# First unit's split queries and keys through DRAM in two halves of the rows

## What was changed

In unit 0, the store of natural to DRAM is cut into rows 0 to 63 and rows 64 to 127, for K and for Q. The transfers into the stacks are cut likewise into two of the four row pairs each; a transfer that was one is two, of half the bytes. The first halves have semaphores of their own, and steps 0 to 3 of unit 0 wait for these alone; step 4 waits for the rest. The low parts of the two jobs are taken by VectorE instead of GpSimd. PLAN and EVENTS, which set the order of all instructions of the kernel, have new numbers; shown are the entries of unit 0 and those up to its first scores (entries behind them are left out), and then the whole code.

```diff
--- before
+++ after
 PLAN = {
-    0: dict(at=7.4838, lead=10.58, rows=1.69, attend=[5.4, 6.83], normal=[4.7879, 7.5842, 9.136]),
+    0: dict(at=-3.6768, lead=10.58, rows=1.69, attend=[5.4198, 6.83], normal=[4.1512, 7.5842, 9.2236]),
...
 EVENTS = [
-    (-86.235, "ctx_load", 0), (-85.789, "x", 0), (-85.69, "WL", "w0"), (-81.405, "WS", "w0", 1), (-74.4659, "mask_load", 0),
-    (-73.4796, "onehot", 0, 0), (-67.5514, "stacks", 0), (-66.793, "split_ctx", 0), (-52.7664, "consts", 0), (-51.6583, "WS", "w0", 0),
-    (-50.6653, "onehot", 0, 1), (-50.3297, "split_x", 0), (-47.9769, "onehot", 0, 3), (-47.0042, "onehot", 0, 2), (-42.5653, "norm_mask", 0),
-    (-39.119, "J", 0, "K"), (-38.717, "J", 0, "Q"), (-37.7242, "stacks", 1), (-35.0727, "norm0", 0), (-28.3946, "ones", 1),
-    (-27.2688, "onehot", 1, 0), (-25.2955, "stack", 0, "K"), (-25.1836, "WS", "w0", 2), (-24.5496, "J", 0, "V"), (-20.2331, "onehot", 1, 2),
-    (-19.5369, "onehot", 1, 1), (-14.6547, "stack", 0, "Q"), (-10.4746, "mask", 0), (-9.0435, "J", 1, "K"), (-7.7545, "onehot", 1, 3),
-    (-7.1709, "WL", "k1"), (-5.0134, "J", 1, "Q"), (-2.0736, "norm_sum", 0, 0), (0.056, "norm_sum", 0, 1), (2.236, "norm_sum", 0, 2),
+    (-95.0966, "ctx_load", 0), (-85.0937, "x", 0), (-83.7927, "mask_load", 0), (-83.6917, "WL", "w0"), (-80.7437, "WS", "w0", 1),
+    (-75.0169, "stacks", 0), (-70.9461, "split_ctx", 0), (-60.2319, "consts", 0), (-58.4562, "WS", "w0", 0), (-57.7952, "split_x", 0),
+    (-52.9588, "onehot", 0, 2), (-52.4525, "onehot", 0, 0), (-52.2091, "onehot", 0, 3), (-52.1985, "norm_mask", 0),
+    (-49.8537, "onehot", 0, 1), (-49.6492, "J", 0, "K"), (-49.2472, "J", 0, "Q"), (-41.3502, "ones", 1), (-41.0503, "norm0", 0),
+    (-40.2244, "onehot", 1, 0), (-39.5704, "stacks", 1), (-38.6036, "first_stack", "K"), (-38.0679, "WS", "w0", 2),
+    (-37.8793, "first_stack", "Q"), (-37.8293, "mask", 0), (-37.7803, "store_rest", "K"), (-37.6803, "store_rest", "Q"),
+    (-37.6015, "J", 0, "V"), (-37.1803, "stack", 0, "K"), (-37.0793, "stack", 0, "Q"), (-32.2485, "onehot", 1, 1), (-32.0795, "onehot", 1, 2),
+    (-26.8821, "ctx_load", 1), (-18.434, "J", 1, "Q"), (-18.1025, "J", 1, "K"), (-17.6099, "onehot", 1, 3), (-13.3575, "norm_sum", 0, 0),
+    (-10.8778, "norm_sum", 0, 1), (-10.8005, "WL", "k1"), (-8.3858, "norm_sum", 0, 2), (-5.511, "x", 1), (-0.8588, "ones", 2),
...
@@ -376,7 +377,7 @@
     step_at = {n: key for key, n in steps.items()}
     first_group_after_ff = min(n for op, n in groups.items() if op[0] > FF_AFTER)
 
-    low_on_dve = [(8, job) for job in ("XT0", "XT1", "Q0", "Q1")]
+    low_on_dve = [(0, job) for job in "KQ"] + [(8, job) for job in ("XT0", "XT1", "Q0", "Q1")]
     low_on_pool = [key for key in sorted(splits, key=splits.get) if key not in low_on_dve]
     low_count = {key: n + 1 for keys in (low_on_dve, low_on_pool) for n, key in enumerate(keys)}
     fc_banks = [max(banks["fc", 0, m], banks["fc", 1, m]) + 1 for m in range(HT)]
@@ -535,6 +536,7 @@
     job_ready, bank_free, lo_done = sem("job_ready"), [sem("bank_free0"), sem("bank_free1")], sem("lo_done")
     lo_dve = sem("lo_dve")
     nat_stored = [sem(f"nat_stored{n}") for n in range(NAT_SLOTS)]
+    first_stored, first_moved = ({job: sem(f"first_{what}_{job}") for job in "KQ"} for what in ("stored", "moved"))
     nat_moved = {(name, par): sem(f"moved_{name}_{par}") for name in ("K", "Q", "K0", "K1", "Q0", "Q1") for par in range(2)}
     v_ready, res_done, biased, ff_biased = sem("v_ready"), sem("res_done"), sem("biased"), sem("ff_biased")
     m_row, mrf_done, m_moved = sem("m_row"), sem("mrf_done"), [sem("m_moved0"), sem("m_moved1")]
@@ -626,7 +628,7 @@
 
                 layer = UNITS[u][0]
                 n = scores[u, s, j]
-                if j == 0 and s in {0: (0,), 3: (0, 1)}.get(layer.name, (0, 2)):
+                if j == 0 and s in {0: (0,) if u else (0, 4), 3: (0, 1)}.get(layer.name, (0, 2)):
                     stacks_ready(u, s)
                 wait(pe, maxima_done, n - 1)
                 if n < first_s_after_ff + 2 and u > FF_AFTER:
@@ -846,7 +848,11 @@
 
                 name = UNITS[u][0].name
                 half = s // 2 if name in (1, 2) else 0
-                for job in {0: ("K", "Q"), 3: ("K0", "Q0") if s == 0 else ("Q1",)}.get(name, (f"K{half}", f"Q{half}")):
+                if u == 0 and s == 0:
+                    pe.wait_ge(first_moved["K"], 16 * 6)
+                    pe.wait_ge(first_moved["Q"], 16 * 3)
+                for job in {0: ("K", "Q") if u or s else (), 3: ("K0", "Q0") if s == 0 else ("Q1",)
+                            }.get(name, (f"K{half}", f"Q{half}")):
                     pe.wait_ge(*stack_moves(u, job))
                 if s:
                     return
@@ -930,6 +936,9 @@
                 act.wait_ge(job_ready, k + 1)
                 if job[0] in "QK":
                     wait(act, nat_stored[nat_slot[u, job]], stored_before[u, job])
+                    for first in "KQ":
+                        if nat_slot[u, job] == nat_slot[0, first] and stored_before[u, job] == 16:
+                            act.wait_ge(first_stored[first], 16)
                 elif job[:2] == "FT" and u == 6:
                     act.wait_ge(job_ready, jobs[7, "Q1"] + 1)
                 elif job == "CT0" and u == 5:
@@ -1587,10 +1596,21 @@
                 tile, width = bounce(u, job)
                 slot = nat_slot[u, job]
                 sp.wait_ge(*lows(u, job))
+                if u == 0:
+                    sp.dma_start(tile[:, 0:64, :].rearrange("h p n -> p h n"),
+                                 f32(NAT[0:64, slot, :, :])).then_inc(first_stored[job], 16)
+                    return
                 sp.dma_start(tile[:, :, 0:width].rearrange("h p n -> p h n"),
                              f32(NAT[:, slot, :, 0:width])).then_inc(nat_stored[slot], 16)
 
-            def do_stack(u, job):
+            def do_store_rest(job):
+
+                slot = nat_slot[0, job]
+                sp.wait_ge(*lows(0, job))
+                sp.dma_start(bounce(0, job)[0][:, 64:P, :].rearrange("h p n -> p h n"),
+                             f32(NAT[64:P, slot, :, :])).then_inc(nat_stored[slot], 16)
+
+            def do_stack(u, job, first=False):
 
                 name, par, slot = UNITS[u][0].name, u % 2, nat_slot[u, job]
                 n = int(job[1]) if len(job) > 1 else 0
@@ -1606,7 +1626,11 @@
                     sp.wait_ge(stack_ones, u - 1)
                 if job[0] == "K" and name == 3:
                     sp.wait_ge(zeroed, 3 * (u - 7))
-                sp.wait_ge(nat_stored[slot], stored_before[u, job] + 16)
+                pairs, moved = (slice(0, 2), first_moved[job]) if first else (slice(0 if u else 2, 4), nat_moved[job, par])
+                if first:
+                    sp.wait_ge(first_stored[job], 16)
+                else:
+                    sp.wait_ge(nat_stored[slot], stored_before[u, job] + 16)
                 for quad, part in enumerate((HI, LO, HI) if job[0] == "Q" else (HI, HI, LO)):
                     if job[0] == "K" and name in (0, 3):
                         heads = tile[part].rearrange("(r f p) n -> f p r n", r=4, f=2)
@@ -1614,7 +1638,7 @@
                             rows = slice(32 * quad + 16 * half, 32 * quad + 16 * half + 16)
                             if name == 0:
                                 dst = KS[rows, par, :, :].rearrange("p (r f c) n -> p f r (c n)", r=4, f=2)[:, half]
-                                sp.dma_start(f32(dst), heads[half]).then_inc(nat_moved[job, par], 16)
+                                sp.dma_start(f32(dst[:, pairs]), heads[half, :, pairs]).then_inc(moved, 16)
                                 continue
                             for a in range(2):
                                 k = 8 * a + 2 * half
@@ -1628,7 +1652,8 @@
                     dst = stack[rows, par, :, :].rearrange("p (r s) n -> p r (s n)", s=step)
                     r0 = first // step if name != 3 else 0
                     dst = dst[:, r0:r0 + 4, (2 * n * TOK if name == 3 else 0):(2 * n * TOK if name == 3 else 0) + 2 * TOK]
-                    sp.dma_start(f32(dst), tile[part].rearrange("(r p) n -> p r n", p=32)).then_inc(nat_moved[job, par], 16)
+                    sp.dma_start(f32(dst[:, pairs]), tile[part].rearrange("(r p) n -> p r n", p=32)[:, pairs]
+                                 ).then_inc(moved, 16)
 
             def do_gather(u, q):
 
@@ -1727,6 +1752,10 @@
                     do_store(*op[1:])
                 elif op[0] == "stack":
                     do_stack(*op[1:])
+                elif op[0] == "first_stack":
+                    do_stack(0, op[1], True)
+                elif op[0] == "store_rest":
+                    do_store_rest(op[1])
                 elif op[0] == "N" and op[3] == 2 and UNITS[op[1]][0].name == 0 and op[2] % 2:
                     do_gather(op[1], op[2] // 2)
                 elif op[0] == "bv2":
```

(57 more changed lines are left out.)

## The program it belongs to

```python
def reference(x, ctx, masks, ...):
    # layer 0: x, ctx as (256 channels, 512 columns) per sequence, 16 heads of 16
    q, k, v = Wq @ x + bq, Wk @ ctx + bk, Wv @ ctx + bv
    attn = softmax(where(kv_mask, (q * scale).T @ k, -inf))     # per head, 512 x 512
    mean, ex2 = attn @ v, attn @ (v * v)
    x = instance_norm(x, mask) * sqrt(relu(ex2 - mean * mean)) + mean
    # layer 1: x + tanh(gate) * (attention(x, layer_norm(ctx)) @ Wo.T), 16 heads of 32
    # layer 2: attention with projection and residual, then a feed-forward of 4 * 512 with gelu
    # layer 3: grouped queries (32 heads of 16 over 8), residual and layer norm
    return x
```

## Baseline

| | value |
|---|---|
| time, median of three | 625.53 us |
| profiled execution, own time | 624.0 us |
| profiled execution, span of the slowest core (core 7) | 622.0 us |
| spans of the eight cores | 613.8 to 622.0 us |
| PE busy | 571.5 us (92%) |
| DVE, ACT, POOL busy | 359.1, 359.2, 291.7 us |
| issue of a 128 KB key_stack transfer to landing, median of the first 45 us | 4.7 us |
| the same of a 256 KB query_stack transfer | 7.6 us |

### Profiler output for the unedited kernel

The page is one execution under the profiler, slowest core; times in us unless marked ns, Lnnn a source line. Parts: engine busy times, 40 slices in busy tenths (PEclk is TensorE's granted clock), DMA queues, the critical chain, the costliest instruction groups (busy, mean ns, idle before and its releaser), DMA issues.

```text
span 622.0 us, 12034 instructions; the slowest of 8 cores (613.8 to 622.0 us)
## 1 busy us (share of the span) xinstructions
PE 571.5 (92%) x4600; PEld 436.5 (70%) x4600; DVE 359.1 (58%) x846; ACT 359.2 (58%) x647; POOL 291.7 (47%) x269
## 2 busy tenths in 40 slices
PE   3699999999999998989998989999999979999994
PEld 2555656576677666778886666899998967777763
DVE  3176676676674354245365478753853247666877
ACT  5545567577866577546635736563433437775670
POOL 4710244265255116895413663543942124784463
PEclk9659999999999999999996999999999979999998
DMA  6893126029223534784666485062422322600001
GB/s 131 183 262 99 42 77 146 18 86 177 67 82 95 141 76 150 238 212 149 172 170 197 122 199 173 22 179 69 152 69 60 111 59 104 150 22 1 1 18 51
DMA packets 36760, 70.50 MB, mean 113 GB/s; under 512 B 6764, under 2 KB 8640, under 8 KB 35424
## 3 DMA queue, kind: packets, MB, share of 16 engines
q1 hardware_dynamic: 34544, 57.94, 35.5%
q10 hardware_dynamic: 2160, 11.80, 5.6%
HBM read 51.22 MB, written 16.25 MB: 108 GB/s over the span
## 4 chain that ended last, share of the span: by engine, by line
PE 68%; ACT 9%; DMA 8%; POOL 7%; issue 3%; DVE 2%; SPq 2%; DVEq 0%; ACTq 0%
PE jobs L292 18%; PE attended L719 14%; PE scores_t L686 9%; PE scores L640 8%; PE scores_t L292 7%; PE scores L292 4%; PE attended L292 4%; ACT probs L897 3%; DMA weights_a_raw<-w_wq 3%; PE scores_t L681 2%; PE scores_t L659 2%; DMA key_stack<-bounce 2%; DMA query_stack<-bounce 1%; DVE minus_max L1115 1%; DMA mask_bytes<-key_mask 1%
## 5 line engine op out<-in xcount | busy, mean ns | idle before, releaser
L897 ACT ACTIVATE probs<-scores_t 128x512 f32<-128x512 f32 x256 | 146.3, 599 | 90.0 <-PE scores_t L686 84.4
L1115 DVE TENSOR_REDUCE minus_max<-scores 128x1 fp32r<-128x512 f32 (+1 forms) x192 | 126.9, 686 | 89.3 <-PE scores L640 88.5
L640 PE MATMUL scores<-key_stack,query_stack 97*128 97x512 f32 (+2 forms) x384 | 113.4, 356 | 7.4 <-DVE minus_max L1115 3.7
L686 PE MATMUL scores_t<-query_stack,key_stack 101*128 101x256 f32 (+1 forms) x512 | 111.7, 304 | 6.6 <-ACT probs L897 3.9
L686 PEld LDWEIGHTS scores_t<-query_stack,key_stack 101*128 101x128 f32 (+1 forms) x512 | 87.9, 194 | 42.3 <-ACT probs L897 14.9
L640 PEld LDWEIGHTS scores<-key_stack,query_stack 97*128 97x128 f32 (+1 forms) x384 | 66.6, 198 | 29.7 <-DVE minus_max L1115 15.9
L719 PE MATMUL attended<-probs,values 128*32 128x256 f32 x1024 | 69.6, 390 | 2.8 <-ACT probs L897 2.5
L1105 DVE CUSTOM_DVE_ANT_0 scores<-scores,mask_clamped 128x256 f32<-128x256 f32 x128 | 51.5, 449 | 28.8 <-PE scores L640 28.3
L1399 POOL TENSOR_TENSOR natural<-natural 128x512 fp32r<-128x512 f32 (+1 forms) x28 | 35.1, 1253 | 59.4 <-ACT natural L960 43.9
L1414 POOL TENSOR_TENSOR probs_halved<-probs 128x512 f32<-128x512 f32 x32 | 41.2, 1296 | 31.3 <-PE attended L719 21.4
L719 PE MATMUL attended<-probs,ones 128*32 128x256 f32 x768 | 52.0, 389 | 0.0
(11 more groups left out here) (186 smaller groups left out, 1016.6 us busy)
## 6 DMA issues: line engine op xcount, KB each, us to landing
bounce<-natural SPq DMA_DIRECT2D x28, 512.0 KB, 3.6
query_stack<-bounce SPq DMA_DIRECT2D x48, 256.0 KB, 5.1
key_stack<-bounce SPq DMA_DIRECT2D x24, 256.0 KB, 5.4
ff_chunk_raw<-w_fc SPq DMA_DIRECT2D x16, 256.0 KB, 3.5
ff_chunk_raw<-w_proj SPq DMA_DIRECT2D x16, 256.0 KB, 3.4
key_stack<-bounce SPq DMA_DIRECT2D x24, 128.0 KB, 4.7
ctx_raw<-ctx SPq DMA_DIRECT2D x4, 512.0 KB, 4.7
weights_b_raw<-w_wk ACTq DMA_DIRECT2D x2, 1024.0 KB, 6.4
```

What stands on the lines that cost most here:

```text
L640: last = pe.matmul(SB[:, n % 2, i * layer.keys:(i + 1) * layer.keys], stack_q(u, depth, qt, q0 + i * P, P), keys, start=True, stop=True)
L686: last = pe.matmul(bank[:, kk * TOK:(kk + 1) * TOK], KS[0:layer.depth, par, blk, (k % 2) * P:(k % 2 + 1) * P], stack_q(u, layer.depth, qt, ...
L897: act.activation(PR[:, steps[u, s] % 2, j, :], AB[:, v % 2, :], ACT.Exp, scale=layer.scale).then_inc(act_done, 1)
L1115: dve.tensor_reduce(dst, src, AX.X, ALU.max, negate=True).then_inc(maxima_done, 1)
```

## A guess before measuring

Behind the start the prediction took TensorE as busy 571.5 of 622 us, so most of the gain would stay. Removing the wait before the first scores gave 625.5 - 1.8 = 623.7 us, range 620.0 to 627.2.

## Measured

The kernel now needs 1.3% more time.

The changed kernel takes 634.91 us (median; 633.78 to 636.27), the kernel before, with one more run, 626.57 us: ratio 1.0128, 95% interval 1.0083 to 1.0172. It is slower by 1.3%; forecast was 623.7 us. Some executions of any of the kernels have one half of the chip at a lower granted clock and are longer: ratios, intervals and mean spans of the cores leave them out, medians keep them, and where the profiled execution of an experiment was one, only cores 4 to 7 are read.

What follows compares the result with a forecast made beforehand.

Steps and rivals of the forecast that it cites:

- The start: the first scores lose their wait for the query stack: Before unit 0's first scores: halved first transfers remove TensorE's idle time, 1.8 us on core 7, about 0.7 to 1 on others.
- the rest of the saving had no taker: Start: stacks ready at about 26.5 us, but TensorE has earlier jobs until 29.32, so 2.8 us go unused.
- The second halves came in time: Unit 0: nine more transfers behind two more stores land near 37 us, before the seventeenth score, due past 40.
- It gives 1.8 us: Whole kernel: the wait removed ahead of the first scores is the only gain counted, 1.8 us off 625.5.
- VectorE is idle, so taking the two low parts there costs nothing: Start: VectorE idles 4.95 us before its weight piece at 18.41, so the low parts are free, saving perhaps 0.3 us each.
- The strongest rival: Start: doubled stores and 18 transfers delay the seventeenth score or unit 1's stores, feed-forward loses a few us: 628 us; no separate chance.
- the rest of the order has only moved about within single waits of under 2 us: Behind the start: reordering was taken as minor, with TensorE busy 571.5 of 622 us, so most of the gain stays.

## Looking back

### Why the prediction was wrong

The main cause of the measured loss is two events of the new order, neither near the start: GpSimd adds the output bias of units 6 and 8 (2.4 us each) just ahead of a VectorE instruction that did not run beside it. With these two events moved back and nothing else, the changed kernel's ratio to the kernel before fell from 1.0128 (1.0083 to 1.0172) to 1.0001 (0.9973 to 1.0030). The two were timed at different times, each beside the kernel before.

- *The start: the first scores lose their wait for the query stack.* Right. The wait, 0.81 us on the mean of the cores and 1.8 on the slowest (0.1 to 1.2 on the others, where 0.7 to 1 was forecast), is gone on all eight. The query transfers of half the bytes landed 2.7 to 4.2 us after issue (core 0), where the last whole one had taken 7.84 us (core 7), and the rest of the saving had no taker, as forecast. The new order without the halves had the wait again, 1.83 us. The second halves came in time, as forecast: up to 60 us no matmul waited for a transfer on any core.
- *It gives 1.8 us.* This term missed. The first scores came at 29.89 us instead of 29.87 on the mean, since the first job starts 0.85 us later. By the forty-fifth of the 256 exponentials the changed kernel is 0.9 us ahead in its one trace. The halves alone, in the old order, give 0.9985 (0.9964 to 1.0007): at most 2.3 us, and not clear of none.
- *VectorE is idle, so taking the two low parts there costs nothing.* This missed too, by what it did to GpSimd. GpSimd no longer waits at about 8 us for the natural tile and goes on to its next fill, of 1.80 us from 7.63. On four cores VectorE's cast of the context stood until that fill was over (2.40 us on core 0, 0.69 on core 7 before), and the first job came at 11.3 us; on three others it came at 9.6. With the low parts on GpSimd and the same new order, no core has that fill there. In the old order with the halves a fill of 3.51 us stands in its place, and the first job came at 13.0 us on cores 4 and 7.
- *The strongest rival: the queue and the DMA are overrun by the added stores and transfers.* It was not what happened: the halves in the old order lose nothing.
- *Behind the start, "the rest of the order has only moved about within single waits of under 2 us".* This is the step that failed, and it holds the loss. It rests on TensorE's waits in the kernel before, and these say nothing of what a new order puts side by side. In unit 8 a cast of 0.29 us on VectorE became 3.94 us (3.93 to 3.95 on all eight cores): it ended only when GpSimd stopped, behind the 2.39 us bias addition and, without a gap, two halvings of together 2.50 us. TensorE stood for 2.34 us, and then ran at granted clock 0.51 (the 1.2 GHz level) for 7 us, on core 0. On the mean of the cores 2.1 us more of idle time and 5.1 us at half clock, worth about half of that, come near the 4.4 us that the stretch grew. In unit 7 two normalising instructions went from 0.99 to 3.02 us behind the same kind of addition, and their stretch grew by 2.1 us. The square root of unit 0, which lost the value job that had covered its two table loads of 1.28 us, cost 3.2 us in its stretch. Moved back it gave those back there, but the whole kernel showed no gain in its time (1.0111 with it alone, against 1.0128): in the same trace a later stretch grew from 45.6 to 46.6 us and an earlier one from 25.0 to 26.5, with more low clock. By the mean span of the cores it is worth 1 to 3 us. How much stays is open.

The Trainium skill states the hold: "SBUF — State Buffer", section "Who interferes with whom", says that VectorE and GpSimd share one pair of ports under an exclusive lock, and that casts and tensor-scalar operations of VectorE in a two-port mode block while GpSimd has it. The trace agrees on the blocking (3.94 for 0.29 us). The Trainium skill says there that whoever issues first gets the pair; in the trace the halvings issued at 550.27, after the cast's start at 548.98, and still ran ahead of it, and there the measurement decides.

With the bias addition of unit 8 alone moved back, its stretch took 7.1 us instead of 11.6, without any low clock. The time (1.0117, 1.0041 to 1.0193) could not show it, but the mean span of the cores did: 5.6 us above the kernel before, where the new order without the halves stood 9.6 above. The bias addition of unit 6 was never moved alone, so its share is known from its stretch only. The two stretches hold 6.5 us and the two moves gave about 8 us in the time, which is within the intervals.

### What to carry to other kernels

When a change comes with a new order of a whole kernel, judge the order by itself: which VectorE casts and tensor-scalar instructions on the path to the next matmul now meet a long GpSimd instruction, or several in a row. Work taken off an engine also moves what stands behind it there: ask what the freed engine does next. Look in the profile for an instruction whose length, not count, has grown. A gap on TensorE is priced with the spell at half clock behind it: here 2.1 us more of waiting made the stretch 4.4 us longer.

### What the runs showed of the hardware

- In unit 8 a VectorE cast did not get in between GpSimd instructions that followed each other without a gap: it waited behind three of them, and ended 0.15 us after the last. At the start of the kernel one did get in between two fills (core 7 of after):

```profile
7.07 1.15 DVE L1324 CAST ctx_split<-ctx_raw 128x1024 fp32r<-128x1024 f32 x1
7.62 2.34 POOL L1501 MEMSET query_stack<- 128x2048 f32 x1
```

  The cast ended at 8.22 us and the second fill took 2.34 us instead of 1.80. What decides between the two is not shown.
- A tensor-scalar over a single row of 512 took 4.83 us at 21 us, behind a multiplication and a fill (0.42 us before). SyncE, which sends that row, waited 1.8 us for it, and TensorE did not.
- VectorE's reductions (1.26 us for two at 332.54, core 0 of after) and its scores-plus-mask instruction (0.43 us at 545.69, beside a halving) kept their length beside GpSimd.
- The low part of 128x512 takes VectorE 0.69 us and GpSimd 1.27 us.
